# Products of the identity in TensorE's gaps ahead of the first scores

## What was changed

A helper is added that multiplies the 128 x 128 float32 identity by itself a given number of times into the first 128 columns of a PSUM bank; no other step reads these results, and the next step that uses the bank overwrites it. It is called at five places of TensorE's head: 5 products ahead of the first context transposes, 2 ahead of the transpose of the biases, 2 ahead of the first V projection, 2 ahead of the first guard half (once V has been copied out of bank 0), and 9 ahead of the second guard half.

```diff
+            def keep_busy(ps, times, users=()):
+
+                evacuated(users)
+                for _ in range(times):
+                    pe.matmul(ps[:, 0:P], ident[:, :], ident[:, :], start=True, stop=True)
+
             pe.wait_ge(idents_made, 3)
 
             def head():
+                keep_busy(bank[3], 5)
                 transpose_c(group(0), bank[3], ())
+                keep_busy(bank[0], 2)
                 turn_biases(bank[3], [(cT_copied, group(0))])
+                keep_busy(bank[0], 2)
                 project_v(group(0), bank[0], ())
                 project_k(group(0), bank[2], ())
                 transpose_x(group(0), bank[1], ())
                 transpose_c(group(1), bank[2], [(kT_ready, group(0))])
                 project_q(group(0), bank[1], [(xnT_copied, group(0))])
+                keep_busy(bank[0], 2, [(vb_ready, group(0))])
                 guard_scores(group(0), 0, ())
+                keep_busy(bank[0], 9)
                 guard_scores(group(0), 1, [(max_ready[0], group(0))])
                 project_k(group(1), bank[0], [(vb_ready, group(0))])
```

## The computation

```python
def xattn(query, context):
    q = (query @ Wq + bq).reshape(B, Tq, H, D)
    kv = (context @ Wkv + bkv).reshape(B, Tk, 2, H, D)
    k, v = kv[:, :, 0], kv[:, :, 1]
    attn = softmax(einsum('bqhd,bkhd->bhqk', q, k) * D ** -0.5)
    return einsum('bhqk,bkhd->bqhd', attn, v).reshape(B, Tq, C) @ Wo + bo

x = x + tanh(g_xattn[0]) * xattn(layernorm(x), ctx_1024)
# ffn: 8 experts of rank 4, one per token (argmax of the gate); inter = relu(x wi^T + wi_b + lora)
x = x + tanh(g_ffn[0]) * ffn(layernorm(x))
```

## The kernel as it stood

| What | us |
|---|---|
| median of 3 runs | 404.08 |
| the profiled execution / its span | 401.99 / 400.2 |
| TensorE, VectorE, ScalarE busy | 378.1 (94%), 303.6 (76%), 291.4 (73%) |
| TensorE's share of the chain of waits | 91% |
| the float32 identity and the two others made (GpSimd) by | 2.28 |
| first context transposes (4): start, length | 4.79, 1.09 |
| transposes of x (4), group 0 and group 1: length | 0.60, 1.06 |
| TensorE idle ahead of the bias transpose (6.65), the V projection (7.71), the first guard half (14.64) | 0.78, 0.82, 0.78 |
| V projection of group 1, at 20.67: length | 1.44 |
| ScalarE idle ahead of its steps at 11.49 and 20.78 | 2.38, 1.50 |
| first scores proper start at | 23.17 |

### Its profile

One profiled execution on the slowest core, in us unless ns is written; L12 is line 12 of the kernel. 1 busy time (PEld: TensorE's weight loads), 2 busy tenths in 40 slices (PEclk: granted clock), 3 DMA queues, 4 the chain that ended last, 5 costly groups with the idle time before them and its releaser, 6 DMA issues.

```text
span 400.2 us, 18479 instructions
## 1 busy us (share of the span) xinstructions
PE 378.1 (94%) x8016; PEld 271.0 (68%) x8016; DVE 303.6 (76%) x734; ACT 291.4 (73%) x537; POOL 87.3 (22%) x108
## 2 busy tenths in 40 slices
PE   3689899999999999999999999999999999999885
PEld 3266658677675868667686867768686776758564
DVE  4668987868799697879978787987878797694720
ACT  3787968688777778778777877877687887866432
POOL 7012504013131302213130311313031132111110
PEclk9899999999999999999999999999999999999999
DMA  6411111102020110102011110302011000100001
GB/s 185 76 54 31 29 29 29 54 29 58 2 84 2 31 54 28 57 2 84 2 55 28 29 57 2 84 2 60 24 29 30 9 25 2 29 2 30 3 10 44
DMA packets 31775, 14.79 MB, mean 37 GB/s; under 512 B 5792, under 2 KB 31567, under 8 KB 31695
## 3 DMA queue, kind: packets, MB, share of 16 engines
q1 hardware_dynamic: 31248, 13.40, 11.9%
q10 hardware_dynamic: 446, 0.20, 0.2%
HBM read 9.41 MB, written 4.19 MB: 34 GB/s over the span
## 4 chain that ended last, share of the span: by engine, by line
PE 91%; ACT 2%; DVE 2%; issue 2%; DMA 1%; ACTq 1%; DVEq 0%
PE bank L1202 14%; PE bank L1183 14%; PE bank L1130 9%; PE s_ps L1116 7%; PE bank L1135 7%; PE bank L1145 5%; PE bank L1071 5%; PE bank L1060 4%; PE bank L1052 4%; PE s_ps L1109 4%; PE bank L1164 4%; PE bank L1190 3%; PE s_ps L1085 3%; PE bank L1035 2%; PE bank L1154 2%; PE bank L1043 2%
## 5 line engine op out<-in xcount | busy, mean ns | idle before, releaser
L392 POOL TENSOR_TENSOR rstd<-var,half_power 128x4 f32<-128x4 f32 x32 | 34.1, 1067 | 270.6 <-DVE var L732 268.8
L539 ACT ACTIVATE pf<-s_ps 128x512 f32<-128x512 f32 x128 | 69.5, 596 | 20.8 <-PE s_ps L1116 19.3
L763 DVE TENSOR_REDUCE mx<-s_ps 128x32 bf16<-128x2048 f32 x32 | 73.4, 2293 | 2.1 <-PE s_ps L1085 2.1
L770 DVE RECIPROCAL linv<-bank 128x128 f32<-128x128 f32 x64 | 61.2, 956 | 15.0 <-PE bank L1135 14.1
L1202 PEld LDWEIGHTS bank<-wot,hid 128*128 128x128 f32 x512 | 60.5, 192 | 11.2 <-issue 10.4
L1183 PE MATMUL bank<-x2nT,wit 128*128 128x512 f32 x128 | 66.5, 601 | 0.0
L1202 PE MATMUL bank<-wot,hid 128*128 128x128 f32 x512 | 63.4, 277 | 2.6 <-ACT hid L559 1.6
L559 ACT ACTIVATE hid<-bank,biasc 128x512 f32<-128x512 f32 x64 | 42.4, 686 | 24.1 <-PE bank L1190 23.8
L504 ACT ACTIVATE qm<-bank,bqm,masks 128x512 f32<-128x512 f32 x64 | 46.6, 786 | 0.4 <-PE bank L1052 0.4
L1130 PEld LDWEIGHTS bank<-pf,vb 128*32 128x32 f32 x2048 | 31.8, 109 | 20.1 <-issue 17.1
L848 DVE TENSOR_TENSOR ot<-bank,x1b 128x512 f32<-128x512 f32 x16 | 11.1, 692 | 43.9 <-PE bank L1202 43.9
(11 more groups left out here) (99 smaller groups left out, 586.4 us busy)
## 6 DMA issues: line engine op xcount, KB each, us to landing
xt<-in_x SPq DMA_DIRECT2D x16, 256.0 KB, 3.0
ct<-in_ctx SPq DMA_DIRECT2D x16, 256.0 KB, 3.4
out<-ot SPq DMA_DIRECT2D x16, 256.0 KB, 3.9
wirows<-in_L_ffn_wi_W SPq DMA_DIRECT2D x1, 256.0 KB
worows<-in_L_ffn_wo_W SPq DMA_DIRECT2D x1, 256.0 KB
wkv<-in_L_xattn_Wkv ACTq DMA_DIRECT2D x1, 128.0 KB, 4.6
wq<-in_L_xattn_Wq ACTq DMA_DIRECT2D x1, 64.0 KB, 3.7
wonat<-in_L_xattn_Wo SPq DMA_DIRECT2D x1, 64.0 KB, 4.2
```

The costliest lines, as they stand in the source:

```text
L539: act.activation(pf[:, p, :, b].rearrange("k g j q -> k g (j q)"), s_ps[:, :, b * J * S:(b + 1) * J * S], ACT.Exp, scale=SCALE).then_inc(( ...
L763: dve.tensor_reduce(mx[:, :, :].rearrange("q j (g r) -> q g r j", g=GH)[:, :, 2 * m:2 * m + 2, :], s_ps[:, :, :].rearrange("q g (r j k) -> ...
L770: dve.reciprocal(linv[:, p, :], ps[:, P:2 * P]).then_inc(linv_ready[p], 1)
```

## Expected

TensorE bounds the kernel (91% of the chain of waits). Opening V 0.8 and K 0.7, later K 0.9, transposes 0.4, V 0.3 give 3.1 us, less 0.3: 2.8, so 401.2 us, 8 in 10 between 399.2 and 403.6.

## Timing with the edit

Change in run time: -0.82%.

The change makes the kernel faster by 0.8%: 400.85 us against 403.66 us (medians of 14 runs each), ratio 0.9918 with a 95% interval of 0.9895 to 0.9941. The ratios here leave out executions over 1.5% above the fastest of their kernel, and are not quotients of the medians, which give 0.7%, 2.8 us. The profiled execution took 399.15 us, its span is 397.4 us; before, 401.99 and 400.2. Its mean granted clock is 0.999, as 7 of the 14 executions have 0.998 or more (median 399.4 us); the other 7 have 0.994 to 0.996 (401.3 us), so TensorE ran at half somewhere in them too. The profile stands for the first kind.

The account below looks back on a forecast made before the run.

Parts of the forecast that it names:

- TensorE's clock in two stretches of the head: Opening V and K projections, and K, transposes and V after the 2.43 us wait, return to full speed: 3.1 us.
- the second drop: Half clock after the 2.43 us wait for the maximum; should not come, as nine products fill that wait.
- The products fit their gaps: Five at half speed take 2.5 us from 2.28 us on; nine at full take 2.2 in the 2.43 us wait.
- the full clock by about 6 us: In the head, TensorE busy nearly throughout from 2.3 us on reaches full clock by about 6 us.
- ScalarE follows: ScalarE's idle 1.5 us ahead of 20.78 and 2.4 us ahead of 11.49 let it follow most of the gain.
- the 0.3 us taken off for new waits: Deduction from the 3.1 us gained in the head, for new waits, leaving 2.8 us.
- The way to slower: Nine products start at half clock, take 4.5 us in a 2.4 us wait: 406.4 us; no separate chance given.

Follow-up runs that it names:

- late products alone: Whole change without the nine products ahead of the first V projection; the 2 and 9 around the first guard half stay: 406.41 us, ratio 1.0064 to before.
- opening products alone: Whole change without the 2 and 9 products around the first guard half; the 5, 2 and 2 ahead of the first V projection stay: 408.01 us, ratio 1.0131 to before.

## Review

### Why the prediction was right in its outcome, and where it missed

Forecast were 401.2 us, 2.9 below the 404.08 known then, and most likely no change over 1% either way; measured were 400.85 us, 2.8 below 403.66, and by the ratio a gain of 0.8%.

- **Main cause: TensorE's clock in two stretches of the head.** The forecast said that matmuls ran there at half speed and would run at full. They do: the opening V and K projections went from 1.98 and 1.84 us to 1.15 and 1.13, and K, transposes and V behind the second guard half from 2.04, 1.06 and 1.44 to 1.13, 0.60 and 1.15, with the granted clock of 0.50 gone from 18 to 19 us. The first scores start 3.37 us earlier (19.80 against 23.17); forecast was 3.1. The faster matmuls account for 1.54 us in the opening and 1.62 behind the second guard half; the other 0.21 are luck, as the weights landed sooner in that execution. That the products cause it is shown by kernels with an instruction stream of the same length, in which waits stand instead: without any product the ratio to the kernel before is 1.0074 (405.97 us), with the opening ones 1.0025 (403.58), with the late ones 0.9970 (402.01), with both 0.9918 (400.85). The sizes of these steps are rough, as the waits ahead of the second guard half overrun by 1.2 to 1.3 us and the two kernels with them ran at half once more in the tail of their profiles. In every profile without products in the late places the stretch behind the guard halves ran at half; in every one without them in the opening, V and K did. The forecast that the second drop would not come holds only for a part of the executions: 7 of 14 have a mean granted clock of 0.998 or more (8 of 58 before), the other 7 still lost some clock, at a place that is not on record, and took 401.3 us in the median instead of 399.4. The Trainium skill's page "TensorE: Matmul & The Clock Gate", Part 1, says that the engine's clock stands at 1.2 GHz by default and is let up to 2.4 GHz by activity; the trace agrees, with K projections of 2.08 us (late products alone, opening) and 1.13 us at the two levels.
- **The products fit their gaps.** Five at half speed were forecast at 2.5 us and took 2.50; nine at full were forecast at 2.2 us in a wait of 2.43 and took 2.27, leaving 0.22 idle. With eighteen the second half came 1.7 us late and the kernel lost 0.8% against the change.
- **Missed: "the full clock by about 6 us".** After the change the two products at 5.48 us still took 1.06 us and those at 6.67 took 0.90, where two at full take 0.71; the full clock came at about 7.1 us, and at 5.4, 6.0 and 8.0 in the three other profiles with the same opening products (where the clock records of the traces begin); before, at 11.1. It cost 0.2 us at most, because the weights of V had landed at 7.3 and the V projection started at 7.50. That V and K ran at full depends on more than the forecast had: with the opening products alone and the weights landing at 8.7 us, after 1.54 us of idle time, V and K ran at half again; in runs with 1.08 and 1.16 us of idle time there they ran at full.
- **ScalarE follows.** The forecast that its idle 2.4 and 1.5 us ahead of two copies in the head would let it follow holds: 0.66 and 0.17 us are left.
- **Missed: the 0.3 us taken off for new waits.** New waits cost 0.1 us up to group 1. What followed was of another kind: 1.1 us more between the first maximum of group 1 and the last one, and 0.6 us less in the tail. Stalls that begin at one place of the 256-instruction blocks of TensorE's stream, where a block has landed too late, make up a large part of both: in the body they cost 1.2 us instead of 0.4, and in the tail two of 0.34 and 0.46 us are gone. The sum (0.1 + 1.1 - 0.6 = 0.6) is near the 0.3 by luck: the same mechanism made the opening products alone slower than before, 408.01 us, and the late ones alone too, 406.41 us; with the stream lengthened to that of the change the same two halves took 403.58 and 402.01 us. The forecast had no term for it.
- **The way to slower** that was named, nine products starting at half clock, did not occur in any profile; in the one with the late products alone the nine took 2.28 us.

Left open: when TensorE asks for the next block, and so why one lands too late at some matmuls and in time at others; why the clock falls in half of the executions of the change, and in the tail of the profiles with waits around the first guard half; and how far products of 8 columns keep the clock. With these in all places the kernel took 403.43 us, 0.5% more than with full products in the late places and waits in the opening, with the same length of stream. Nine of its 10 executions show a mean granted clock under 0.998 against two of 12, and the ones above it agree (401.59 us, and a median of 401.75); so the difference goes with the clock, but where it fell is not on record.

### What to carry to other kernels

Where a wait of some microseconds ends in a row of matmuls at half speed, unread products that are no longer than the wait can keep the clock (in at least 31 of 48 executions here); measure the length of one at the clock it will start at, since what runs over the wait is paid in full. Judge such a small edit on the whole kernel and with a control of the same instruction count: a few dozen instructions more or less at the front moved the edges of the instruction blocks through the body and were worth up to 4 us in 400, more than the edit itself. Look at the granted clock of every execution, too: one profile can show a kind of execution that is not the common one. The trace of the head alone would have called the late half of this change a gain; by itself it was a loss.

### What the runs showed of the hardware that was not expected

- Gaps of 0.12 to 0.78 us in rows of small matmuls begin at instruction 193 or 194 of a block of 256 (counted in the trace; in nine profiles one lone gap, of 0.15 us, stands elsewhere), and come or go with the place of the stream (14 with the opening products alone, one with 44 more instructions ahead). They end 1.23 to 1.60 us after the packet of instructions with the same number as the block has landed; none of 558 such places is passed sooner than 1.2 us after it.
- A float32 product of 8 columns on 128 x 128 weights lasts nearly as long as one of 128: 0.46 against 0.50 us each in the five at the start.
- A fulfilled wait is not free on TensorE: 36 instructions of two waits each took about 3.7 us, some 0.1 us each.
- The weights of K and V landed 4.3 to 6.2 us after they were asked for (at 3.0 us) over nine profiles, so at 7.3 to 9.2 us; the head's start moves with it. The three profiles from the chip of the kernels with waits have 5.7 to 6.2, the others 4.3 to 5.7.
- The granted clock is shown as 1.00 ahead of its first record (at 11.1 us before the change), also from 8 to 9 us, where the V projection ran at half: in an opening the lengths of known matmuls tell the level.
- Of 58 executions of the kernel before, 8 have a mean granted clock of 0.998 or more, 33 of 0.994 to 0.996 and 17 of 0.992 or less; the medians in one chip's 29 (without one of 407.9 us) are 401.5, 403.0 and 404.3 us.
